# Last GEMM in one stage with banded attention and selection, the low parts of every second weight row made on GpSimd

## The diff under test

The two stages become one. A lead of None in `staggered` marks work that is called in each step of the last turn alone. There, from the step behind the last scores on, ScalarE makes the high parts of the weights, VectorE the low parts of the even rows and GpSimd those of the odd rows; TensorE multiplies the first tiles of the GEMM in units of six matmuls, placed by a table of steps; the rest of the first four tiles follows the mask, and the other twelve run in a loop. The GEMM writes the two banks of PSUM that held the scores, one for each half of the outputs, and works through all chunks of one half and then of the other (the first tile: both halves for each chunk). ScalarE copies each half to one of four buffers in SBUF, from which VectorE makes the output; before, VectorE read PSUM, in four banks. The GEMM's buffers lie over those of the attention that are done with: the low weights over the raw ones, the high ones over the keys, rows, copies, residuals and bias over others.

The diff, cut: the functions of ffn1 that were moved with new names alone, the new semaphores, and attention0, which only moved in the file, are left out.

```diff
@@ -639,11 +639,15 @@
 
 
 
-    top = max(lead for lead, _ in stages)
+    top = max(lead for lead, _ in stages if lead is not None)
     assert top <= per_loop
 
     def step(i, s, last):
         for lead, f in stages:
+            if lead is None:
+                if last:
+                    f(s)
+                continue
             place = s + lead
             if place < 0 or (last and place >= per_loop) or (s < 0 and f in started):
                 continue
@@ -921,11 +1226,19 @@
     middle = lambda g: (g * NT1 + NT1 // 2) // 4
     with Stage(nc) as ctx:
         sb, ps, sem = scope(nc, ctx)
+        ctx.sems.extend(e.later)
+        with ExitStack() as under:
+            first_sb = scope(nc, under)[0]
+            raw = first_sb("f1_raw", [P, NC, D]); qs = first_sb("a_qs", [P, 2, DPAD]); ks = first_sb("a_ks", [P, 2, 4, DPAD])
+        f1_lo = sb("f1_lo", [P, NC, D], F32R)
+        f1_hi_t = sb("f1_xt_hi", [P, 2, NC, P], F32R)
+        f1_gap = sb("f1_gap", [P, 2 * DPAD - 2 * D])
+        f1_hi = sb("f1_hi", [P, NC, D], F32R)
+        raw_in = [sem(f"f1_raw_in{r}") for r in range(NC)]
+        row_mask = sb("row_mask", [P, D])
...
+        f1_rows = rows4(area(vraw, "a b c", 2 * D), 2)
+        y = [rows4(area(sm, "a b c", 3 * D), 3)[:, n, :] for n in range(3)] + [area(probs, "a b c", D)]
+        f1_xin = rows4(area(att_t, "a b", 4 * D), 4)
+        biasb = area(osb, "a b c", D)
+        f1_out = x2
...
+            def ending(s):
+                if s == 8:
+                    sp.wait_ge(v_ready, 2 * B + START)
+                    for k in range(2):
+                        sp.wait_ge(xt_out[k], 16 * (B // 2 - 2) + START)
+                    load_rows(0, 0, 0)
+                    load_rows(1, 1, 0)
+                if s == 11:
+                    load_rows(2, 2, 0)
+                if s == 14:
+                    load_rows(3, 3, 0)
+                    sp.wait_ge(back, done(N - 1))
+                    sp.dma_start(biasb, e.i["bf1"].partition_broadcast(P)).then_inc(bias_in, 16)
+                if s == 16:
+                    load_rows(4, 4, 0)
+                if s == 18:
+                    sp.wait_ge(o_mm, done(B - 1))
+                    for k in range(2):
+                        sp.wait_ge(x3_out[k], 16 * (B // 2 - 2) + START)
+                    load_x(0, 0, 0)
+                    load_x(1, 1, 0)
...
+            def weights_lo(s):
+                if 9 <= s <= 12:
+                    r = 2 * s - 17
+                    pool.wait_ge(whi, r + 1)
+                    pool.tensor_tensor(f1_lo[:, r, :], raw[:, r, :], f1_hi[:, r, :].bitcast(F32), ALU.subtract).then_inc(wlo[1], 1)
+
+            staggered(pool, N, PER, [(11, shift), (11, values), (4, each(residual)), (3, each(deviation)), (None, weights_lo)])
...
+            def weights_lo(r):
+                dve.wait_ge(whi, r + 1)
+                dve.tensor_tensor(f1_lo[:, r, :], raw[:, r, :], f1_hi[:, r, :].bitcast(F32), ALU.subtract).then_inc(wlo[0], 1)
...
+            def output(t, s, i):
+                k = s % 2
+                dve.wait_ge(based, t + 1)
+                dve.wait_ge(out_sem[k], 32 * (2 * i + s // 2) + START)
+                for h in range(2):
+                    part = slice(h * 512, h * 512 + 512)
+                    dve.wait_ge(copied, 2 * t + h + 1 + START)
+                    dve.scalar_tensor_tensor(f1_out[:, k, part], y[s][:, part], gate(t), row_mask[:, part],
+                                             ALU.mult, ALU.mult).then_inc(gated, 1)
+                for h in range(2):
+                    part = slice(h * 512, h * 512 + 512)
+                    dve.wait_ge(gated, done(2 * t + h))
+                    dve.tensor_tensor(f1_out[:, k, part], f1_out[:, k, part], f1_xin[:, s, part], ALU.add).then_inc(f1_sum, 1)
+
+            def ending(s):
+                if s == 10:
+                    rows_lo(0, 0, 0)
+                if 9 <= s <= 12:
+                    weights_lo(2 * s - 18)
+                if s == 13:
+                    rows_lo(1, 1, 0)
+                if s == 16:
+                    rows_lo(2, 2, 0)
+                if s == 19:
+                    rows_lo(3, 3, 0)
+
+            staggered(dve, N, PER, [(0, each(lowest)), (12, mask), (12, maximum), (7, divide), (None, ending),
+                                    (3, each(moments)), (0, each(choose))], opening=clusters)
...
+            staggered(dve, B, 4, [(4, rows_lo), (0, base), (0, output)], started=(rows_lo,))
...
+            def weights_hi(r):
+                act.activation(f1_hi[:, r, :], raw[:, r, :], ACT.Copy).then_inc(whi, 1)
+
+            def rows_hi(t, s, i):
+                act.wait_ge(r_in[s % 2], 16 * (2 * i + s // 2 + 1))
+                act.wait_ge(mm, 2 * t - 2 + START)
+                act.activation(flat(f1_hi_t[:, s % 2]), f1_rows[:, s % 2, :], ACT.Copy).then_inc(xhi, 1)
+
+            def copy_out(t, s, h):
+                part = slice(h * 512, h * 512 + 512)
+                act.wait_ge(mm, done(2 * t + h))
+                act.wait_ge(gated, free(2 * t + h, 8))
+                act.activation(y[s][:, part], s_bank[:, h, :], ACT.Copy).then_inc(copied, 1)
+
+            def ending_open(s):
+                if s == 14:
+                    copy_out(0, 0, 0)
+                    copy_out(0, 0, 1)
+                if s == 16:
+                    copy_out(1, 1, 0)
+                if s == 18:
+                    copy_out(1, 1, 1)
+                if s == 19:
+                    copy_out(2, 2, 0)
+
+            def ending(s):
+                if s == 9:
+                    act.wait_ge(scored, done(N - 1))
+                    for r in range(NC):
+                        act.wait_ge(raw_in[r], 16)
+                if s == 10:
+                    rows_hi(0, 0, 0)
+                if 9 <= s <= 12:
+                    weights_hi(2 * s - 18)
+                    weights_hi(2 * s - 17)
+                if s == 13:
+                    rows_hi(1, 1, 0)
+                if s == 15:
+                    rows_hi(2, 2, 0)
+                if s == 18:
+                    rows_hi(3, 3, 0)
+                if s == 20:
+                    copy_out(2, 2, 1)
+                    rows_hi(4, 0, 1)
+                    copy_out(3, 3, 0)
+                    copy_out(3, 3, 1)
+
+            def next_rows(u, s, i):
+                rows_hi(u + HEAD, s, i + 1)
+
+            def copies(u, s, i):
+                for h in range(2):
+                    copy_out(u + HEAD, s, h)
+
+            staggered(act, N, PER, [(None, ending_open), (10, exponential), (2, each(normalise)), (1, each(rows_out)),
+                                    (0, each(chances)), (9, turn_out), (5, attention_out), (4, each(projected)),
+                                    (8, value_out), (None, ending)])
+            staggered(act, B - HEAD, 4, [(1, next_rows), (0, copies)], started=(next_rows,))
...
+            def chunk(t, s, h, c):
+                for x, w in ((f1_hi_t, f1_hi), (f1_hi_t, f1_lo), (f1_lo_t, f1_hi)):
+                    m = pe.matmul(s_bank[:, h, :], x[:, s % 2, c, :], w[:, c, h * 512:(h + 1) * 512],
+                                  start=c == 0 and w is f1_hi and x is f1_hi_t, stop=c == NC - 1 and x is f1_lo_t)
+                if c == NC - 1:
+                    m.then_inc(mm, 1)
+
+            def half(t, s, h, chunks=range(NC)):
+                if chunks[0] == 0:
+                    pe.wait_ge(xlo, done(t))
+                    pe.wait_ge(copied, free(2 * t + h))
+                for c in chunks:
+                    chunk(t, s, h, c)
+
+            def unit(n):
+                t, j = n // 8, n % 8
+                if t:
+                    half(t, t, j // 4, range(2 * (j % 4), 2 * (j % 4) + 2))
+                    return
+                if j == 0:
+                    pe.wait_ge(added, done(N - 1))
+                    pe.wait_ge(xlo, done(0))
+                pe.wait_ge(wlo[j % 2], j // 2 + 1)
+                for h in range(2):
+                    chunk(0, 0, h, j)
+
+            UNITS = {10: (0, 2), 11: (2, 4), 12: (4, 6), 13: (6, 8), 14: (8, 10), 15: (10, 12), 16: (12, 15), 17: (15, 18),
+                     18: (18, 21), 19: (21, 23), 20: (23, 26)}
+
+            def ending(s):
+                for n in range(*UNITS.get(s, (0, 0))):
+                    unit(n)
+
+            def both(u, s, i):
+                for h in range(2):
+                    half(u + HEAD, s, h)
+
             staggered(pe, N, PER, [(0, each(logits)), (12, score), (4, project), (1, each(turn_rows)), (5, turn_attention),
-                                   (9, turn), (8, value), (7, turn_back)])
+                                   (9, turn), (8, value), (7, turn_back), (None, ending)])
             pe.wait_ge(chosen, done(B - 1))
             pe.matmul(x_bank[0:NCL, 0, 0:1], seen[:], ones[:], start=True, stop=True).then_inc(fin_pe, 1)
+            unit(26)
             pe.wait_ge(fin, 1)
             for h in range(2):
```

(234 more changed lines are left out.)

612 lines of the change are left out of this document (172 added, 440 removed).

## The program it belongs to

```python
x = x + tanh(g_xattn[0]) * L0_xattn(layernorm(x), ctx, ...)
x = x + tanh(g_ffn[0]) * L0_ffn(layernorm(x), ...)
x = x + tanh(g_xattn[1]) * L1_xattn(layernorm(x), ctx, ...)    # banded attention: 16 keys for each query
x = x + tanh(g_ffn[1]) * L1_ffn(layernorm(x), ...)

def L1_ffn(input, weight, bias, centroids, assignments):
    x = input.reshape(-1, 1024)
    hits = softmax(x @ centroids.T / 0.1) > 0.01               # 64 clusters
    query_sel = any(hits, axis=1)                              # a gate for each token
    cluster_sel = any(hits, axis=0)                            # over all tokens
    row_sel = cluster_sel[assignments]                         # a mask of the 1024 outputs
    dense = x @ weight.T + bias
    return where(query_sel[:, None] & row_sel[None, :], dense, 0)
```

## Baseline

| | before |
|---|---|
| time, median of 3 runs | 2106.86 us (2104.93 to 2106.89) |
| time of the profiled execution | 2106.68 us |
| its span | 2104.9 us |
| TensorE busy | 1963.7 us (93%) |
| VectorE busy | 1060.7 us (50%) |
| ScalarE busy | 657.0 us (31%) |
| GpSimd busy | 386.6 us (18%) |

### Profiler output for the unedited kernel

One profiled execution on the slowest core, in us unless ns is written; L12 is line 12 of the kernel. 1 busy time (PEld: TensorE's weight loads), 2 busy tenths in 40 slices (PEclk: granted clock), 3 DMA queues, 4 the chain that ended last, 5 costly groups with the idle time before them and its releaser, 6 DMA issues. The chain is left out here.

```text
span 2104.9 us, 50557 instructions
## 1 busy us (share of the span) xinstructions
PE 1963.7 (93%) x20126; PEld 1592.8 (76%) x20126; DVE 1060.7 (50%) x1860; ACT 657.0 (31%) x1114; POOL 386.6 (18%) x348
## 2 busy tenths in 40 slices
PE   7999899999995999999999999998799999976998
PEld 7999899999994777777776577776476767755887
DVE  5444331211113555555554565553787878845443
ACT  2222221111101344444443111211366666642010
POOL 0000000000005311111110300000565556630000
PEclk9999999999996999999999999999799999987999
DMA  5332444333347444455442455444754444413442
GB/s 194 121 120 100 160 148 160 137 131 118 131 153 318 187 186 180 186 220 190 181 181 72 170 184 190 181 174 165 214 154 135 128 129 138 129 72 130 150 149 80
DMA packets 149434, 328.68 MB, mean 156 GB/s; under 512 B 56432, under 2 KB 82672, under 8 KB 141104
## 3 DMA queue, kind: packets, MB, share of 16 engines
q1 hardware_dynamic: 147344, 326.04, 43.4%
q10 hardware_dynamic: 1952, 0.60, 0.1%
HBM read 200.25 MB, written 125.83 MB: 155 GB/s over the span
## 5 line engine op out<-in xcount | busy, mean ns | idle before, releaser
L1553 ACT ACTIVATE a_pt<-a_st_bank 128x1024 f32<-128x1024 f32 x128 | 131.1, 1024 | 268.4 <-PE a_st_bank L1599 268.4
L1086 POOL TENSOR_TENSOR a_sm<-a_sm,a_nmax 113x1024 f32<-113x1024 f32 x84 | 159.6, 1906 | 95.7 <-DVE a_nmax L1139 95.7
L1499 DVE TENSOR_REDUCE a_nmax<-a_s_bank 128x8 f32<-128x1024 f32 x128 | 156.5, 1223 | 21.0 <-PE a_s_bank L1587 14.5
L212 PE MATMUL q_qb<-q_xt_hi,wq_hi 128*128 128x256 f32 x512 | 146.4, 286 | 2.8 <-DVE wq_lo L154 2.8
L212 PE MATMUL kv_banks<-kv_ct_hi,wk_hi 128*128 128x256 f32 x512 | 145.7, 285 | 2.9 <-DVE wk_lo L154 2.9
L212 PE MATMUL q_qb<-q_xt_lo,wq_hi 128*128 128x256 f32 x512 | 145.7, 285 | 0.0
L212 PE MATMUL q_qb<-q_xt_hi,wq_lo 128*128 128x256 f32 x512 | 145.7, 284 | 0.0
L212 PE MATMUL kv_banks<-kv_ct_hi,wk_lo 128*128 128x256 f32 x512 | 145.0, 283 | 0.0
L212 PE MATMUL kv_banks<-kv_ct_lo,wk_hi 128*128 128x256 f32 x512 | 145.0, 283 | 0.0
L1264 PE MATMUL a_s_bank<-a_ks,a_qs 64*49 64x256 f32 x1344 | 97.1, 405 | 30.6 <-DMA a_ks<-k 10.9
L1133 DVE TENSOR_TENSOR a_sm<-a_s_bank,a_band 113x1024 f32<-113x1024 f32 x84 | 102.6, 1222 | 27.7 <-PE a_s_bank L1264 25.3
(11 more groups left out here) (210 smaller groups left out, 4579.3 us busy)
## 6 DMA issues: line engine op xcount, KB each, us to landing
a_qs<-q SPq DMA_DIRECT2D x32, 1024.0 KB, 5.4
a_ks<-k SPq DMA_DIRECT2D x32, 1024.0 KB, 7.2
k<-raw SPq DMA_DIRECT2D x32, 512.0 KB, 4.6
f_xin<-x SPq DMA_DIRECT2D x32, 512.0 KB, 4.4
a_vraw<-v SPq DMA_DIRECT2D x32, 304.0 KB
q_xin<-in_x SPq DMA_DIRECT2D x16, 512.0 KB, 6.2
q<-q_out_lo SPq DMA_DIRECT2D x16, 512.0 KB, 3.9
q<-q_out_hi SPq DMA_DIRECT2D x16, 512.0 KB, 4.8
```

Of the source, the lines that this page charges most:

```text
L212: m = pe.matmul(out, a(x, c), b(y, c), start=(i + j == 0), stop=(len(terms) * j + i == n - 1))
L1086: pool.tensor_tensor(sm[live, k], sm[live, k], nmax[live, k, :].unsqueeze(2).to_broadcast([LIVE, 16, KEYS]), ALU.add).then_inc(shifted, 1)
L1499: dve.tensor_reduce(to, s_bank[:].rearrange("p b (h x) -> p b h x", h=4), X, ALU.max, negate=True).then_inc(maxed, 1)
L1553: act.activation(pt[:, s % 2], st_bank[:].rearrange("p b (h x) -> p (b h) x", h=4), ACT.Exp).then_inc(expd, 1)
```

## A guess before measuring

TensorE was taken to bound the last 250 us, except in the attention's drain. From 1856.4 us, 27 us attention, 174 us GEMM and about 7 us tail end near 2064 us; with 4 to 5 us of waiting, 2070 us, range 2062 to 2083.

## Measured

Change in run time: -1.3%.

| | before | after |
|---|---|---|
| time, median of 4 | 2106.88 us | 2078.54 us (2077.27 to 2083.73) |
| ratio, 95% interval | | 0.9872 [0.9854, 0.9890] |
| span of the profiled execution | 2104.9 us | 2082.0 us |
| from the end of the last scores to the end | 248.5 us | 225.0 us |

The kernel is 28 us faster. The profiled execution is the longest of the four, 2083.73 us. In the two traces everything up to the last scores is alike: they end at 1856.4 us before and at 1857.0 us after. So the last row of the table, the span less that point, is the part to compare; later runs are compared by it too.

A forecast was written before the change was run, and what follows sets the result against it.

The forecast's parts named there:

- Direction and main cause: Attention's drain: 162 of the GEMM's 768 matmuls fill it and the stage boundary goes; span 41 us earlier; faster 0.94.
- The boundary that went: Stage boundary between attention and GEMM: TensorE does nothing for 8.1 us there; the change removes it.
- matmuls of the attention, at full clock: From 1856.4 us, the end of the last scores: 27 us of attention work left for TensorE.
- GEMM, 768 matmuls: Last GEMM: none of its matmuls is removed; 768 x 0.226 = 174 us, without TensorE waiting.
- waits of TensorE: Before the first unit in the drain: TensorE stands some 4 to 5 us for the first rows' low part.
- work at half clock behind the waits: GEMM matmuls in the drain: no term for a lower clock; all counted at 0.226 us, the pace at clock 1.00.
- tail behind the last matmul: End of the kernel, behind the GEMM's last matmul: about 7 us.
- The mis-sized term: GEMM's pace: 0.226 us a matmul, from 707 matmuls in 160 us in the kernel before.
- Where it could have ended slower: GEMM's loop: one pair of banks, four copied tiles; 3.5 us wait on each of 12 tiles gives 2108 us; slower 0.03.

## Looking back

### Why the prediction was right, and where its sum fell short

**Direction and main cause: shown.** The prediction said that TensorE stands idle, or at half clock, for much of the attention's drain, and that 162 of the GEMM's 768 matmuls laid into it, with the stage boundary gone, end the kernel up to 41 us earlier. 2070 us were forecast (2062 to 2083), 2078.5 us measured: 28 us faster. With everything else of the change kept, but no matmul of the GEMM ahead of the mask, the kernel took 2109.8 us, ratio 1.001 [0.999, 1.003] to the kernel before. So the overlap is the cause of the gain. The boundary that went is worth little by itself: in that run the 9 us without a matmul were gone, but with the splitting of the weights moved into the drain the mask came 6.6 us later, and the GEMM began only 2.5 us earlier than before.

**The sum.** From the end of the last scores on, in the profiled execution:

| term | forecast | measured |
|---|---|---|
| matmuls of the attention, at full clock | 27 us | 26.7 us (not measured: what is left of the 225.0 us) |
| GEMM, 768 matmuls | 174 us (0.226 us each) | 179.5 us (141.61 us / 606 = 0.2337 us each) |
| waits of TensorE | 4 to 5 us | 7.6 us (3.5 + 2.9 + 1.2) |
| work at half clock behind the waits | none | 4.9 us |
| tail behind the last matmul | 7 us | 6.3 us |
| sum | 212 to 213 us | 225.0 us |

The profiled execution is the longest of the four: it misses the forecast sum by about 12.5 us, the median time by 8.5 us (2078.5 us for 2070 us). All three of the terms that were off (pace, waits, clock) were off the same way; the range to 2083 us was wide enough to hold them.

*The mis-sized term: 0.226 us a matmul.* The prediction took the distance of the matmuls over from the trace of before as if it belonged to the matmul. It belongs to the layout as well. With unused bytes between the buffers alone, so that weights and rows begin at the same place modulo 512 bytes as they did before the change, 531 instead of 516 matmuls went through in 120 us, 0.226 us each, and the time fell to 2071.7 us (2069.8 to 2077.9). The pace is the 5.5 us of this row, the largest piece of the miss. The order of the matmuls, half after half in one bank, is not the reason: it was unchanged in that run. The exact rule is open, since rows (with the buffers behind them) moved by 192 bytes in the kernel before brought 0.228 us and no change of time.

*The waits.* The forecast had one, of TensorE's first GEMM matmuls for the low part of the first rows, since ScalarE's list is full there. It came and was sized well (3.5 us for 4 to 5 us); it fell to 0.3 us when those rows were split a step earlier. The 2.9 us for low parts from GpSimd were not forecast. 2.4 us of them come from the order of its list: the last odd row was ready to be split, but stood behind the deviation of a normalisation, a small operation that waited 2.8 us for VectorE; with the row ahead of the deviation that wait was gone. VectorE was late there since its list has the last even row's low part ahead of the statistics that the deviation needs: it could begin that part only at 1887.1 us, when ScalarE's high part was done, and took 2.39 us for it, not 1.22 us. So 1.2 us of the 2.8 us come from the slower low part, the rest from the order of the lists.

In the trace VectorE's slow operations end about one undisturbed length behind an operation of GpSimd, and the reverse. The low part of 2.26 us ended 1.1 us behind GpSimd's addition of a residual, GpSimd's subtraction of 3.36 us (2.35 us alone) ended 2.2 us behind that low part, and VectorE's next one, of 2.39 us, 1.1 us behind that subtraction. The Trainium skill, in "SBUF — State Buffer", section "SBUF: two separate sides", says that a VectorE operation with two inputs in SBUF and a GpSimd operation that reads SBUF take a shared pair of ports in turn, for a whole instruction; the trace agrees, with these three distances.

*GpSimd's share*: no gain and no loss from it is clear of the spread. With all low parts on VectorE the kernel took 2081.4 us, with overlapping ranges; with the row ahead of the deviation, 2078.3 us. Each time one wait went, others took most of its place. In the first 20 us behind the last scores ScalarE is busy for 14.0 us and VectorE for 12.3 us, against TensorE's 15.4 us, so there is little slack for them; that this is the reason isn't shown.

*The clock.* The forecast held it at 1.00. Behind the 3.5 us wait twelve matmuls ran at 0.50 and took 5.46 us, later another twelve took 2.80 us at 1.00; 0.4 us for the projection behind them, 1.1 us for six matmuls of the GEMM and 0.8 us for a transpose behind the 2.4 us wait come to it. It isn't the same in every execution: behind the same 3.5 us wait the twelve took 4.58 us with GpSimd's list reordered, and with the buffers moved the clock stayed at 1.00. The Trainium skill, in "TensorE: Matmul & The Clock Gate", section "What's actually happening", says that the slow clock is the default and activity lifts it; the trace agrees, with 0.52 over the drain before and 1.00 over the 33 us ahead of the mask after. The other executions of the changed kernel are 5.0 to 6.5 us shorter than the profiled one, with a mean granted clock of 0.975 and 0.976 instead of 0.973, so part of these 4.9 us belongs to this execution alone; how much isn't shown.

**Where it could have ended slower**, by waits in the loop for banks or copies: it did not. Behind the mask the 606 matmuls follow each other without a gap, so ScalarE's copies and one pair of banks are enough.

### What to carry to other kernels

A drain of a software pipeline in which TensorE idles can take the next GEMM's matmuls: here 162 of them gave the whole 28 us, while the merged stage without them gave nothing. When a kernel's buffers move, don't take the pace of its matmuls for granted: count matmuls per 120 us before and after, for 3% of this GEMM lay in the addresses. In crowded steps, taking away one wait was worth only what the next one left: look at the whole list of waits, not at the longest.

### What the runs showed of the hardware that was not expected

- The distance of back-to-back 128x512 fp32r matmuls depends on where their operands lie in SBUF: 0.226 us, 0.228 us or 0.233 us (531, 526 or 516 in 120 us, all at clock 1.00). Moving buffers, with the instructions unchanged, took it from 0.233 to 0.226 us in the new kernel and from 0.226 to 0.228 us in the old one.
- After the same wait of 3.5 us, TensorE's next twelve matmuls took 5.46 us in one profiled execution, at a granted clock of 0.50, 4.58 us in another, and 2.97 us at 1.00 in a third.
- Subtracting one 128x1024 row took VectorE 1.22 us alone, 2.26 us begun during GpSimd's addition of such a row, and 2.39 us begun during GpSimd's subtraction. GpSimd's subtraction took 2.35 us alone and 3.36 us when begun during VectorE's. VectorE's test for hits, only 128x64, took 1.92 us when begun during GpSimd's subtraction, and 0.25 us in the kernel with all low parts on VectorE.
